# Shared pruning of 24 cosine blocks among VectorE, GpSimd and ScalarE, with TensorE's column sums in another place

## What was changed

For the first 24 of the 26 blocks of each cosine pass (`SHARED`) the last 512 columns (`SHARE`) are pruned by GpSimd: one operation marks where `prod` is at least the threshold (in bfloat16), a second multiplies `slot` with the marks. ScalarE then copies the 512 pruned columns with an accumulator, which gives their row sum (`conn_share`); it does so for block k-1 between the exponential and the sign of block k. VectorE prunes the other 2815 columns, and adds the two row sums after the pass. PE's column sums wait for both prunes, and their place in PE's order moves: block k-2's now stand ahead of block k's fourth piece, and after that piece come the first three pieces of block k+1. VectorE's first piece of a block also waits for GpSimd's marks of the block two before. A load into a buffer that such a block held waits for ScalarE's sum too. GpSimd runs one more reduction without a use after the last shared block, before the node softmax.

The core of the diff:

```diff
+SHARE = 512
+SHARED = NB - 2
@@ late_stream, on SyncE
                     sp.wait_ge(block_done, EARLY_RING + free)
+                    behind = free - 1 - BASE[f"cos{it}"]
+                    if kind in ("cos", "down") and 0 <= behind < SHARED:
+
+                        sp.wait_ge(share_summed, it * SHARED + behind + 1)
@@ GpSimd
+            def prune_share(it, k):
+                slot = slot_of(f"cos{it}", k)
+                cols = slice(N - SHARE, N)
+
+                pool.wait_ge(row_cut, it * NB + k + 1)
+                if it * SHARED + k:
+                    pool.wait_ge(share_pruned, it * SHARED + k)
+                pool.tensor_scalar(share_marks[:, :], prod[k % 2][:, cols], cut[:, k % 2:k % 2 + 1], None, ALU.is_ge)\
+                    .then_inc(share_marked, 1)
+                pool.wait_ge(share_marked, it * SHARED + k + 1)
+                pool.tensor_tensor(slot[:, cols], slot[:, cols], share_marks[:, :], ALU.mult).then_inc(share_pruned, 1)
...
                 node_softmax(2 * it)
+                for k in range(SHARED):
+                    prune_share(it, k)
+
+                pool.partition_all_reduce(tiny["unused"][:, :], ones32[:, 0:1], P, RADD).then_inc(reduction_loaded, 1)
                 node_softmax(2 * it + 1)
@@ PE, columns and the order of product
                         pe.wait_ge(pruned, it * PRUNES + k + 1)
+                        if k < SHARED:
+                            pe.wait_ge(share_pruned, it * SHARED + k + 1)
...
                     for k in range(2, NB):
+                        columns(k - 2)
                         piece(k, 3)
                         if k + 1 < NB:
-                            piece(k + 1, 0)
-                            piece(k + 1, 1)
-                        columns(k - 2)
-                        if k + 1 < NB:
-                            piece(k + 1, 2)
+                            for c in range(3):
+                                piece(k + 1, c)
@@ ScalarE
+                def sum_share(k):
+                    at = place(ROW_ORDER["cos"][k])
+                    act.wait_ge(share_pruned, it * SHARED + k + 1)
+                    if it * SHARED + k:
+                        act.wait_ge(share_summed, it * SHARED + k)
+                    act.activation(share_sink[:, :], slot_of(f"cos{it}", k)[:, N - SHARE:N], ACT.Copy,
+                                   accum_out=small["conn_share"][:, at:at + 1]).then_inc(share_summed, 1)
+
                 for k in range(NB):
-                    exp_and_sign(k)
+                    exps(f"cos{it}", k)
+                    if 0 < k <= SHARED:
+                        sum_share(k - 1)
+                    sign(k)
@@ VectorE
+            link(dve.memset(small["conn_share"][:, :], 0.0))
...
                             dve.wait_ge(pruned, g // 2 * PRUNES + k - 1)
+                            dve.wait_ge(share_marked, g // 2 * SHARED + min(k - 1, SHARED))
...
-                    dve.scalar_tensor_tensor(out=slot[:, 0:N], in0=prod[k % 2][:, 0:N],
-                                             scalar=cut[:, k % 2:k % 2 + 1], in1=slot[:, 0:N], op0=ALU.is_ge,
+                    cols = slice(0, N - SHARE if k < SHARED else N)
+                    dve.scalar_tensor_tensor(out=slot[:, cols], in0=prod[k % 2][:, cols],
+                                             scalar=cut[:, k % 2:k % 2 + 1], in1=slot[:, cols], op0=ALU.is_ge,
                                              op1=ALU.mult, accum_out=S["conn"][:, at:at + 1]).then_inc(pruned, 1)
...
                 dve.wait_ge(pruned, it * PRUNES + NB)
-
+                dve.wait_ge(share_summed, (it + 1) * SHARED)
+                link(dve.tensor_tensor(S["conn"], S["conn"], S["conn_share"], ALU.add))
```

More of the change, by code:

```diff
@@ L266, in build_program @@
                  ("mean", "var", "structural", "colsum", "imp", "comp", "blocked", "norm", "rnorm",
-                  "conn", "node_z", "node_e", "dv", "edeg")}
-        tiny = {n: sb(n, 1, F32) for n in ("pmax", "gmax", "ngmax", "psum_", "gsum", "thr", "query_shift")}
+                  "conn", "conn_share", "node_z", "node_e", "dv", "edeg")}
+        tiny = {n: sb(n, 1, F32) for n in ("pmax", "gmax", "ngmax", "psum_", "gsum", "thr", "query_shift", "unused")}
         max4 = sb("max4", 2 * 4, F32)
+        share_marks = sb("share_marks", SHARE, BF16)
+        share_sink = sb("share_sink", SHARE, BF16)
         row_rz = sb("row_rz", 3, F32)
@@ L398, in build_program @@
         pruned = sem("pruned")
+        share_marked = sem("share_marked")
+        share_pruned = sem("share_pruned")
+        share_summed = sem("share_summed")
+        reduction_loaded = sem("reduction_loaded")
         product_free = sem("product_free")
@@ L581, in _ @@
                     add_tail(it, k)
-                pool.partition_all_reduce(tiny["thr"][:, :], ones32[:, 0:1], P, RADD).then_inc(reduction_ready, 1)
+                pool.partition_all_reduce(tiny["unused"][:, :], ones32[:, 0:1], P, RADD).then_inc(reduction_ready, 1)
                 node_softmax(2 * it)
+                for k in range(SHARED):
+                    prune_share(it, k)
+                pool.partition_all_reduce(tiny["unused"][:, :], ones32[:, 0:1], P, RADD).then_inc(reduction_loaded, 1)
                 node_softmax(2 * it + 1)
@@ L1136, in _, with sign @@
                 node_exp(2 * it)
-                def exp_and_sign(k):
-                    exps(f"cos{it}", k)
+                def sign(k):
                     act.wait_ge(row_cut, it * NB + k + 1)
```

## The program it belongs to

```python
cos = xn @ xn.T
edge_scores = jax.nn.softmax(cos * H / TAU, axis=1)
edge_mask = (edge_scores >= th_edge) & comp_mask[:, None]
H_pruned = H * edge_mask
connectivity = H_pruned.sum(axis=1)
node_scores = jax.nn.softmax(connectivity * feat_mag / TAU)
connected = (H_pruned * edge_mask).sum(axis=1) > 0
vdeg = jnp.maximum(H_pruned.sum(axis=1), EPS)
edeg = jnp.maximum(H_pruned.sum(axis=0), EPS)
agg = H_pruned.T * dv_isqrt[None, :] @ transformed
msg = dv_isqrt[:, None] * (H_pruned @ agg)
```

## Baseline

| | us |
|---|---|
| median of 3 runs | 1742.68 |
| the profiled execution | 1744.64 |
| its span, first to last instruction | 1742.8 |
| PE busy over the span | 1522.8 (87%) |
| DVE busy over the span | 1184.0 (68%) |
| ACT busy over the span | 692.8 (40%) |
| POOL busy over the span | 186.5 (11%) |

### Its profile

How to read it: one execution, slowest core, us unless ns; L and a number is a source line. 1 busy time by engine, 2 the same in 40 slices (tenths; PEclk the granted TensorE clock), 3 DMA queues, 4 the chain that set the end, 5 groups by cost and what they waited for, 6 DMA issues and landing times.

```text
span 1742.8 us, 23830 instructions
## 1 busy us (share of the span) xinstructions
PE 1522.8 (87%) x10171; PEld 637.9 (37%) x10171; DVE 1184.0 (68%) x1668; ACT 692.8 (40%) x540; POOL 186.5 (11%) x109
## 2 busy tenths in 40 slices
PE   6789998999999997787787799999997787787895
PEld 2234433434444343333332344443342333332442
DVE  0000304677505997999989797117989999989897
ACT  0000102433212775777720342115767777700441
POOL 0000000000001990000000000005960000000000
PEclk9999999999999999888899999999998888899998
DMA  9979597899799993656589999999983555599993
GB/s 402 427 287 419 223 427 280 273 345 409 297 422 381 425 420 134 218 203 225 196 332 425 426 422 425 428 425 418 413 362 111 210 211 215 197 409 426 425 426 157
DMA packets 60617, 578.38 MB, mean 332 GB/s; under 512 B 6240, under 2 KB 6496, under 8 KB 20832
## 3 DMA queue, kind: packets, MB, share of 16 engines
q1 hardware_dynamic: 60512, 576.87, 82.0%
HBM read 575.14 MB, written 1.70 MB: 331 GB/s over the span
## 4 chain that ended last, share of the span: by engine, by line
PE 51%; DVE 24%; DMA 21%; ACT 2%; issue 1%; SPq 0%; DVEq 0%; POOL 0%; ACTq 0%
PE ps L596 48%; DMA slot<-adj 10%; DVE pairs L1384 10%; DVE slot L1535 8%; DMA arena<-adj_t 7%; DMA slot<-adj_t 3%; PE ps L948 2%; DVE slot L1563 1%; DVE slot L1577 1%; ACT pairs L1125 1%; DVE hats L1577 0%; ACT arena L1143 0%; DVE negmax L1395 0%; ACT hats L1162 0%; DVE cur L1215 0%
## 5 line engine op out<-in xcount | busy, mean ns | idle before, releaser
L1384 DVE CUSTOM_DVE_ANT_1 pairs<-ps,slot 128x832 f32<-128x832 f32 x352 | 342.9, 1021 | 13.7 <-PE ps L596 5.0
L1125 ACT ACTIVATE pairs<-pairs,negmax 128x3327 f32<-128x3327 f32 x88 | 270.0, 3069 | 117.2 <-DVE negmax L1395 117.2
L596 PE MATMUL ps<-slot,cur 128*64 128x512 f32 (+1 forms) x1536 | 281.8, 516 | 32.4 <-DVE slot L1563 19.2
L596 PE MATMUL ps<-hats 64*128 64x416 f32 x832 | 226.6, 655 | 90.4 <-DVE max L1384 88.8
L596 PE MATMUL ps<-arena 64*128 64x416 f32 (+1 forms) x1072 | 208.2, 525 | 1.0 <-DMA arena<-adj 0.5
L1535 DVE SCALAR_TENSOR_TENSOR slot<-pairs,cut,slot 128x3327 f32<-128x3327 f32 x52 | 191.1, 3676 | 0.1
L596 PEld LDWEIGHTS ps<-slot,cur 128*64 128x64 f32 x1536 | 103.6, 137 | 206.5 <-issue 164.2
L1143 ACT ACTIVATE arena<-pairs,cut 128x3328 fp8e4<-128x3328 f32 x52 | 159.7, 3072 | 26.3 <-DVE cut L1527 26.3
L562 POOL TENSOR_SCALAR cur<-pairs,row_rz 128x768 f32<-128x768 f32 x32 | 70.5, 2204 | 878.0 <-DVE row_rz L1485 873.2
L596 PEld LDWEIGHTS ps<-hats 64*128 64x128 f32 x832 | 78.6, 217 | 203.1 <-DVE max L1384 179.8
L1193 DVE COPY pairs<-ps 128x512 f32<-128x512 f32 x3 | 2.1, 692 | 194.9 <-PE ps L596 194.9
(11 more groups left out here) (190 smaller groups left out, 1626.3 us busy)
## 6 DMA issues: line engine op xcount, KB each, us to landing
slot<-adj SPq DMA_DIRECT2D x162, 1664.0 KB, 9.2
slot<-adj_t SPq DMA_DIRECT2D x64, 1664.0 KB, 15.3
arena<-adj_t SPq DMA_DIRECT2D x26, 1664.0 KB, 23.5
arena<-adj_t SPq DMA_DIRECT2D x52, 832.0 KB, 6.5
arena<-adj SPq DMA_DIRECT2D x15, 1664.0 KB, 14.4
pairs<-adj SPq DMA_DIRECT2D x15, 1664.0 KB, 15.6
pairs<-adj_t SPq DMA_DIRECT2D x12, 1664.0 KB, 14.1
hats<-adj SPq DMA_DIRECT2D x8, 1664.0 KB, 14.3
```

The lines of the kernel that those rows point to most:

```text
L596: return pe.matmul(o, l, r, start=start, stop=stop, skip_group_check=True)
L1125: act.activation(bufs[b][:, 0:N], bufs[b][:, 0:N], ACT.Exp, bias=negmax[:, b:b + 1], accum_out=rowsum[:, b:b + 1]).then_inc(exp_done, 1)
L1384: dve.tensor_tensor_reduce(out=pieces3(bufs[k % len(bufs)], c), in0=pieces_psum(piece_place(name, k, c)[0]), in1=pieces3(slot_of(name, k), ...
```

## Measured

New time over old: 0.9968, so close to no change.

The changed kernel takes 1737.32 us (median; 1735.26 to 1740.69) against 1742.99 for the kernel before on the same chips: a ratio of 0.9968, with a 95% interval of 0.9960 to 0.9976, or 5.6 us less (4.2 to 7.0). Forecast were 1738.7 and 4.0 us less. The profiled execution took 1737.79 with a span of 1735.9 (before 1744.64 and 1742.8).

The account below looks back on a forecast made before the run. VectorE's 7.89 us block period was taken to bound the cosine pass. 23 x 0.34 = 7.8, plus 0.7, less 0.2 and 6.3, leaves 2.0 a pass, 4.0 in all: 1738.7 us, range 1725 to 1756 (the forecast's own 1733 to 1744).

Parts of the forecast that it names:

- a forecast of 0.34: VectorE's chain in a shared block: first piece 0.39 us sooner after the prune's start, less 0.05, leaving 0.34 a block.
- The added wait: VectorE, ahead of a block's first piece: one more wait, for GpSimd's marks, taken to cost 0.05 us.
- The landing waits: VectorE's waits for row blocks to land: 0.7 us a pass, expected to go as buffers come back some 4 us sooner.
- the sum at the end: VectorE, end of a pass: adding the shared column's row sum, one small operation, taken as 0.2 us a pass.
- The copy of 512 columns: ScalarE, between exponential and sign: 0.8 us with its accumulator read, hidden with 0.5 us to spare in a 7.55 period.
- GpSimd's two operations: GpSimd in each shared block: 1.5 and 1.25 us, some 2.9 with gaps, beside VectorE's pieces, which take 4.06.
- The reduction without a use: GpSimd, under the last two unshared blocks: hides bringing its reduction code back, up to 8.7 us a pass if uncovered.
- The charge of 6.3 a pass: VectorE waiting for TensorE's fourth piece behind column sums at a low clock: 9 falls at 0.7 us, 6.3 a pass.
- They start with the threshold and run beside the pieces: GpSimd's two operations in a block: some 2.9 us, beside VectorE's pieces of 4.06, asked for a block later.
- The clock that holds: Rival, TensorE's new gaps too short for the clock to fall: no waits, 8.3 us a pass gained, 1726.1; chance 0.17.
- The clock low in every second block: Rival, fourth piece late by 1.5 us in 12 blocks: 9.7 us lost a pass, 1762 (1752 at 1.1); chance 0.18.
- GpSimd in the prune: Rival, GpSimd's second operation runs into VectorE's prune: each 0.5 us costs 11.5 a pass, 1762; chance 0.10.

Follow-up runs that it names:

- the fourth piece first: Changed kernel with one swap on TensorE: block k's fourth piece ahead of the column sums of block k-2; 1724.20 us, ratio 0.9888 to the kernel before.
- the filled gap: Changed kernel plus 14 matmuls of zeros behind each block's third piece, in TensorE's idle gap; 1724.16 us, ratio 0.9891 to the kernel before.
- the order alone: Kernel before with only TensorE's new order, nothing new on GpSimd or ScalarE and VectorE pruning all columns; 1763.64 us, ratio 1.0115.
- the 48 of 4.50 us: Changed kernel with the fourth piece ahead of the sums, GpSimd's compare made to fall beside VectorE's prune in every block; 1778.98 us, ratio 1.0211.
- the order alone with 14 matmuls: Kernel before with only TensorE's new order, plus 14 matmuls of zeros behind each block's third piece; 1761.64 us, ratio 1.0102.
- with 24: Kernel before with only TensorE's new order, plus 24 matmuls of zeros behind each block's third piece; 1737.95 us, ratio 0.9971.

## Afterwards

### Why the prediction held, and where it didn't

**The gain.** The prune at 3.14, the exponential ending last, the threshold waiting for ScalarE in every block: as predicted. 0.36 a block was measured for a forecast of 0.34, a period of 7.53 for 7.55. The added wait cost 0.03 rather than 0.05 (threshold to first piece 0.24 against 0.21 in the earlier trace rows). The landing waits went; the sum at the end took 0.22 (874.13 to 874.35) for 0.2. With the fourth piece first the passes gave 17.1 us (393.5 to 376.4); the prediction's price for both passes without waits for TensorE was 16.6.

**ScalarE and GpSimd.** The copy of 512 columns holds ScalarE 0.61 with a read of 0.19 beside the sign's start, forecast 0.8 in all. GpSimd's two operations take 1.56 and 1.09, forecast 1.5 and 1.25, and the piece beside them keeps a median of 1.021, as in the earlier trace rows. All of it lies where it was put, from block 1 on. The reduction without a use ran at 863.2, some 12 us ahead of the softmax's own at 875.1, behind which VectorE waited 0.5 as before: hidden, as forecast.

**TensorE's order.** Its idle gaps of 1.59 and 2.29 were forecast as 1.6 and 2.3. The charge of 6.3 a pass was 6.25 by the swap. But its parts were off in both directions. Forecast were 9 falls of the clock at 0.7 a pass, 18 and 12.6 us in both. Measured were 13 waits after a low clock, worth 10.2 us (5.9 less 0.59 in pass 1; 4.9 in the steady part of pass 2), 0.8 each. I took three of four of the longer gaps to bring the clock down; it was 13 of 23. That the sum agreed is luck: the first blocks' wait of 2.1, which I had not priced, made up for most of the 2.4 by which the falls came out too small.

**The step that failed.** "They start with the threshold and run beside the pieces" is not so for block 0. Its threshold stands directly ahead of its own prune (676.03 and 676.22), and in the kernel before as well (679.3 and 679.5): block 1's pieces have been read by then, while ScalarE's first exponential ran. GpSimd's first compare is held, TensorE idles 4.30 us for it, the clock is low behind that gap, and block 2's fourth piece is late by 0.6 and 1.5 us, 2.1 in all. I looked for a collision in the steady blocks only, from a threshold's end to the next prune, and priced it as a rival for all 23.

**The rivals.** The clock that holds is what the filled gap makes of the kernel: 1724.16, for 1726.1 in the prediction. The clock low in every second block comes nearest to true in the order alone (20 us lost, waits of at most 1.2), where the undivided prune leaves longer gaps (2.1 to 2.8 in its timeline), and not here. GpSimd in the prune is real and happens once a pass. The Trainium skill's page SBUF — State Buffer, section Who interferes with whom, has a VectorE instruction with two SBUF inputs contend with a GpSimd one that reads SBUF, and whichever issues first block the other while it runs. Block 0's compare of 4.52 and the 48 of 4.50 us agree that one is blocked, and so do the pieces, which have one SBUF input and take 1.021 beside the same compare. Which one is blocked doesn't follow the start in the trace: 46 of the 48 compares start 0.01 us ahead of their prune, and it was the compare that was held. A lead that small can't decide on the rule; a compare well ahead of a prune was not tried.

### What to carry to other kernels

When a step is moved ahead of another on one engine, price the moved order at the engine's slow clock too: here the same order cost 20 us at a granted clock of 0.92 and nothing at 1.00, and one swap that put the wanted result first was worth as much as holding the clock. The kernel with that swap, 1724.20 or 1.1% under the kernel before, beats both kernels of this case, and adding zeros to it gave no more. When work is shared out to GpSimd, look at the first and last block on their own, where the order of the other engines differs from the steady one.

### What the runs showed of the hardware

GpSimd's compare stands still for nearly the whole of a two-input prune on VectorE: 1.56 us became 4.50 beside a prune of 3.14, and 1.35 of the 4.50 lie behind the prune's end. This was so also where the trace has the compare starting 0.01 us first, and the prune lost nothing in any of 48 blocks.

TensorE's clock doesn't follow from the idle gap alone. In the changed kernel the sums were slow after 13 of 23 gaps of 2.29 us and after none of 1.59; in the order alone with 14 matmuls they were slow after 17 of 23 gaps of 1.94, and with 24 the clock stayed at 1.00 with gaps of 1.38. Matmuls of zeros into unused PSUM columns held it at 0.98 to 1.00 in two kernels (14 in the changed one, 24 in the order alone); in the four others with such matmuls it was 0.92 to 0.96. 14 of them take 0.95 us.
